# A decoder layer in float32 halves: softmax division moved behind the value product, values packed as high and low parts

**Trace summary.** How to read it: one execution, slowest core, us unless ns; L and a number is a source line. 1 busy time by engine, 2 the same in 40 slices (tenths; PEclk the granted TensorE clock), 3 DMA queues, 4 the chain that set the end, 5 groups by cost and what they waited for, 6 DMA issues and landing times. The chain is left out here.

```text
span 4335.6 us, 84574 instructions
## 1 busy us (share of the span) xinstructions
PE 3992.6 (92%) x26560; PEld 3505.3 (81%) x26560; DVE 3063.5 (71%) x7042; ACT 2710.5 (63%) x7408; POOL 2133.6 (49%) x2271
## 2 busy tenths in 40 slices
PE   5999999999999986999999999999959999999998
PEld 4888888888888875888888888888848888888887
DVE  5888888888888886777777777777744444444444
ACT  4777777777777773555555555555536666666665
POOL 5555655555555542445445445455434444444443
PEclk9999999999999997999999999999969999999999
DMA  3443334433344433444454454444421111111110
GB/s 105 99 104 87 87 88 104 107 92 87 87 97 105 103 83 115 100 127 110 104 132 108 104 131 104 114 120 104 123 86 33 38 39 44 36 36 36 41 44 32
DMA packets 156248, 379.25 MB, mean 87 GB/s; under 512 B 32212, under 2 KB 36948, under 8 KB 154388
## 3 DMA queue, kind: packets, MB, share of 16 engines
q1 hardware_dynamic: 156196, 378.60, 33.8%
HBM read 126.82 MB, written 50.86 MB: 41 GB/s over the span
## 5 line engine op out<-in xcount | busy, mean ns | idle before, releaser
L1635 DVE TENSOR_TENSOR e_diff<-e_recon_bank,e_xT 128x512 f32<-128x512 f32 x512 | 331.5, 687 | 594.7 <-PE e_recon_bank L47 585.9
L1587 ACT ACTIVATE e_diff<-e_diff,e_dcol 128x256 f32<-128x256 f32 x1024 | 508.6, 498 | 220.1 <-DVE e_diff L1635 220.0
L960 ACT ACTIVATE r_sT_hi<-r_scores 128x384 fp32r<-128x384 f32 x512 | 251.8, 492 | 514.3 <-DVE r_scores L1074 512.6
L373 ACT ACTIVATE a_prob<-a_scores,a_nmax 128x256 f32<-128x256 f32 x512 | 241.5, 472 | 291.9 <-DVE a_nmax L435 291.8
L442 DVE TENSOR_SCALAR a_prob<-a_prob,a_rden 128x256 f32<-128x256 f32 (+1 forms) x1024 | 393.6, 426 | 18.1
L45 PE MATMUL a_proj<-a_w_hi,a_xt_hi 128*128 128x512 f32 x768 | 321.9, 419 | 74.7 <-DVE a_w_lo L524 33.0
L307 POOL TENSOR_TENSOR a_rstd<-a_var,a_power 128x16 f32<-128x16 f32 x128 | 372.9, 2914 | 10.0
L1074 DVE TENSOR_TENSOR r_scores<-r_scores,r_mtab 128x256 f32<-128x256 f32 x512 | 218.4, 427 | 205.3 <-PE r_scores L1246 202.5
L1550 POOL TENSOR_TENSOR e_h_hi<-e_h,e_ones 128x256 fp32r<-128x256 f32 x256 | 158.8, 620 | 415.7 <-ACT e_h L1580 415.7
L1083 DVE TENSOR_TENSOR r_sT_lo<-r_scores,r_sT_hi 128x384 fp32r<-128x384 f32 x512 | 281.6, 550 | 109.4 <-ACT r_sT_hi L960 109.3
L45 PE MATMUL e_recon_bank<-e_h_hi,e_dec_hi 128*128 128x256 f32 x1024 | 294.3, 287 | 35.4 <-POOL e_h_lo L1552 35.4
(11 more groups left out here) (219 smaller groups left out, 14607.9 us busy)
## 6 DMA issues: line engine op xcount, KB each, us to landing
a_stack<-a_qkT_hi SPq DMA_DIRECT2D x512, 128.0 KB, 2.5
r_stack<-r_qkT_hi SPq DMA_DIRECT2D x512, 128.0 KB, 2.4
r_xbuf<-x SPq DMA_DIRECT2D x65, 512.0 KB, 5.1
a_stack<-a_qkT_lo SPq DMA_DIRECT2D x256, 128.0 KB, 2.5
r_stack<-r_qkT_lo SPq DMA_DIRECT2D x256, 128.0 KB, 2.4
a_xt_raw<-xT SPq DMA_DIRECT2D x33, 512.0 KB, 6.0
r_ct_raw<-ctxT SPq DMA_DIRECT2D x33, 512.0 KB, 4.9
a_xtok<-x SPq DMA_DIRECT2D x32, 512.0 KB, 7.2
```

Source lines behind the costliest of these rows:

```text
L373: act.activation(prob[:, slot, 0:2 * P], SB[slot % 2][:, 0:2 * P], ACT.Exp, bias=nmax[:, slot, 1:2], accum_out=den[:, slot, 1:2])
L960: act.activation(sT_hi[:, k], SB[k][:, 0:3 * P], ACT.Copy).then_inc(s_shi, 1)
L1587: last = act.activation(diff[:, k, c * T:(c + 1) * T], diff[:, k, c * T:(c + 1) * T], ACT.Square, bias=dcol[:, at:at + 1], accum_out=sq[:, ...
L1635: dve.tensor_tensor(diff[:, k], RB[k][:], xT[:, par, 2 * k:2 * k + 2].rearrange("p c t -> p (c t)"), ALU.subtract).then_inc(s_diff, 1)
```

**Starting point.**

| what | value |
|---|---|
| profiled execution, its own time | 4,337.44 us |
| span of its profile | 4,335.6 us |
| mean granted clock | 0.982 |
| busy over the span: PE, DVE, ACT, POOL | 92%, 71%, 63%, 49% |
| division of the probabilities, L442, DVE, x1024 | 393.6 us, 426 ns each |
| reciprocal, L439, DVE (500 to 1500 us) | 158 ns each, 322 times |
| low part of an output pair, L452, DVE, 32x512 | 686 ns each |
| low part of q or k, L299, POOL, 128x512 | 1,297 ns each |
| high part of q or k, L363, ACT, 128x512 | 632 ns each |
| low part of values, L430, DVE, 128x512 | 681 ns each |

**Reference program.**

```python
h, s = 16, 32
k = _ln((x @ Wk.T).reshape(b, t, h, s), kln_w, kln_b)
q = _ln((x @ Wq.T).reshape(b, t, h, s), qln_w, qln_b)
v = (x @ Wv.T).reshape(b, t, h, s)
dot = jnp.einsum('bqhs,bkhs->bhqk', q, k) / np.sqrt(s)
dot = jnp.where(causal, -jnp.inf, dot)
attn = jax.nn.softmax(dot, axis=-1)
out = jnp.einsum('bhqk,bkhs->bqhs', attn, v).reshape(b, t, e)
x = _layernorm(x + out @ Wu.T)
...
```

**Modification.** The probabilities are no longer divided; the sums of a sequence are inverted at once, spread over 32 features of each head, transposed on TensorE (eight transposes) and multiplied on the finished outputs. High and low parts of the values of a head lie side by side in one stationary tile of 65 columns (the 65th is zero), so that a head needs four matmuls and not six; ScalarE copies the lower rows of the result and VectorE adds the upper ones. High and low parts of q and k are made on VectorE (before on ScalarE and GpSimd), the low part of the output on GpSimd (before VectorE). The projections alternate between both banks, and the slots of turns, output and v projections are dealt anew. Splits of x on GpSimd move from slots 9, 11, 14, 15 to 8, 9, 11, 13.

```diff
-        v_hi = sb("v_hi", [P, 2, TT, D], F32R)
-        v_lo = sb("v_lo", [P, 2, TT, D], F32R)
+        low = sb("low", [S, 2, 2 * T])
+        v_pack = sb("v_pack", [P, 2, TT * HEADS * 2 * S + 2], F32R)
+        v_parts = [v_pack[:, par, 0:TT * HEADS * 2 * S].rearrange("p (t h s) -> p t h s", t=TT, h=HEADS) for par in range(2)]
         nmax = sb("nmax", [P, 4, 2])
-        den = sb("den", [P, 4, 2])
-        rden = sb("rden", [P, 4, 2])
+        den = sb("den", [P, 2, TT, HEADS])
+        rden = sb("rden", [P, TT, HEADS])
         prob = sb("prob", [P, 4, 3 * P])
         pT_hi = sb("pT_hi", [P, 2, 3 * P], F32R)
         pT_lo = sb("pT_lo", [P, 2, 3 * P], F32R)
-        oT_hi = sb("oT_hi", [P, 2, C, T], F32R)
-        oT_lo = sb("oT_lo", [P, 2, C, T], F32R)
+        out = sb("out", [P, 2, C, T])
+        oT_hi = sb("oT_hi", [P, C, T], F32R)
+        oT_lo = sb("oT_lo", [P, C, T], F32R)
...
-        OUT_SLOTS = {7: 0, 9: 1, 11: 2, 13: 3, 15: 4, 1: 5, 3: 6, 5: 7}
-
-
-        QK_SLOTS, QK_BANK = (0, 2, 4, 6), (0, 1, 0, 1)
-        U_SLOTS, U_BANK = (8, 10), 1
-        TURN_SLOTS, TURN_BANK = (6, 8, 9, 11), 0
-        V_SLOTS, V_BANK = (12, 14), (1, 0)
+        OUT_SLOTS = {6: 0, 8: 1, 10: 2, 12: 3, 14: 4, 0: 5, 2: 6, 4: 7}
+        SUM_SLOTS = {7: 0, 9: 1, 11: 2, 13: 3, 15: 4, 1: 5, 3: 6, 5: 7}
+
+
+        QK_SLOTS, R_SLOTS, TURN_SLOTS = (0, 2, 4, 6), (2, 4), (6, 8, 10, 12)
+        U_SLOTS, U_BANK = (10, 12), (1, 0)
+        V_SLOTS, V_BANK = (8, 14), (0, 1)
...
-            def split_qk(hj, par, g):
-                n = 2 * hj + par
-                t, qk = g // 2, g % 2
-                pool.wait_ge(s_qkhi, 4 * n + g + 1)
-                pool.tensor_tensor(qkT_lo[:, qk, :, t * P:(t + 1) * P],
-                                   qkn[:, g].rearrange("p (c t) -> p c t", c=C),
-                                   qkT_hi[:, qk, :, t * P:(t + 1) * P].bitcast(F32), ALU.subtract).then_inc(s_qklo, 1)
 
...
+            def out_lo(hj, par, k):
+                pool.wait_ge(s_ohi, 2 * (2 * hj + par) + k + 1)
+                cs = slice(2 * k, 2 * k + 2)
+                pool.tensor_tensor(oT_lo[:, cs], out[:, par, cs], oT_hi[:, cs].bitcast(F32), ALU.subtract).then_inc(s_olo, 1)
...
-                for s in range(HEADS if here else 13):
+                for s in range(HEADS if here else 15):
                     if proj and s == 0:
                         pool.wait_ge(s_v, 2 * i + 2)
                     if proj and s - 1 in QK_SLOTS:
                         normalise(*after(hj, par), QK_SLOTS.index(s - 1))
-                    if proj and s - 1 in TURN_SLOTS:
-                        split_qk(*after(hj, par), TURN_SLOTS.index(s - 1))
-                    if proj and s in (9, 11, 14, 15):
-                        split_x(hj + 1, par, (9, 11, 14, 15).index(s))
+                    if prev and s in (4, 6):
+                        out_lo(*before(hj, par), (4, 6).index(s))
+                    if proj and s in (8, 9, 11, 13):
+                        split_x(hj + 1, par, (8, 9, 11, 13).index(s))
...
-                act.activation(qkn[:, g], PB[TURN_BANK][:], ACT.Identity, bias=cols[:, 2 * qk + 1:2 * qk + 2],
+                act.activation(qkn[:, g], PB[g % 2][:], ACT.Identity, bias=cols[:, 2 * qk + 1:2 * qk + 2],
                                scale=cols[:, 2 * qk:2 * qk + 1]).then_inc(s_val, 1)
-                act.wait_ge(s_val, 4 * n + g + 1)
-                if g == 0 and later:
-                    for r in range(HC):
-                        act.wait_ge(s_stack[r], STACK * n)
-                act.activation(qkT_hi[:, qk, :, t * P:(t + 1) * P], qkn[:, g].rearrange("p (c t) -> p c t", c=C),
-                               ACT.Copy).then_inc(s_qkhi, 1)
...
+            def exponent(g, par, s):
+                slot, h = s % 4, head_of(s)
                 act.wait_ge(s_mx, g + 1)
                 act.activation(prob[:, slot, 0:2 * P], SB[slot % 2][:, 0:2 * P], ACT.Exp, bias=nmax[:, slot, 1:2],
-                               accum_out=den[:, slot, 1:2])
+                               accum_out=den[:, par, 1, h:h + 1])
                 act.activation(prob[:, slot, 2 * P:3 * P], SB[slot % 2][:, 2 * P:3 * P], ACT.Exp, bias=nmax[:, slot, 0:1],
-                               accum_out=den[:, slot, 0:1]).then_inc(s_exp, 1)
...
-            def out_hi(hj, par, p):
+            def low_rows(hj, par, p):
                 act.wait_ge(s_o, 8 * (2 * hj + par) + p + 1)
-                place, src = of_pair(oT_hi, par, p)
-                act.activation(place, src, ACT.Copy).then_inc(s_ohi, 1)
+                act.activation(low[:, p % 2], OB[p % 2][S:2 * S, :], ACT.Copy).then_inc(s_low, 1)
...
+            def qk_hi(hj, par, g, later=True):
+                n = 2 * hj + par
+                t, qk = g // 2, g % 2
+                dve.wait_ge(s_val, 4 * n + g + 1)
+                if g == 0 and later:
+                    for r in range(HC):
+                        dve.wait_ge(s_stack[r], STACK * n)
+                dve.tensor_copy(qkT_hi[:, qk, :, t * P:(t + 1) * P],
+                                qkn[:, g].rearrange("p (c t) -> p c t", c=C)).then_inc(s_qkhi, 1)
+
+            def qk_lo(hj, par, g):
+                n = 2 * hj + par
+                t, qk = g // 2, g % 2
+                dve.wait_ge(s_qkhi, 4 * n + g + 1)
+                dve.tensor_tensor(qkT_lo[:, qk, :, t * P:(t + 1) * P],
+                                  qkn[:, g].rearrange("p (c t) -> p c t", c=C),
+                                  qkT_hi[:, qk, :, t * P:(t + 1) * P].bitcast(F32), ALU.subtract).then_inc(s_qklo, 1)
...
-                dve.tensor_tensor(v_lo[:, par, t], PB[V_BANK[t]][:], v_hi[:, par, t].bitcast(F32), ALU.subtract).then_inc(s_vlo, 1)
+                dve.tensor_tensor(v_parts[par][:, t, :, S:2 * S], heads(PB[V_BANK[t]]), v_parts[par][:, t, :, 0:S].bitcast(F32),
+                                  ALU.subtract).then_inc(s_vlo, 1)
...
-            def divide(g, slot):
-                dve.wait_ge(s_exp, g + 1)
-                dve.reciprocal(rden[:, slot], den[:, slot]).then_inc(s_rden, 1)
-                dve.wait_ge(s_rden, g + 1)
-                for t, cs in ((1, slice(0, 2 * P)), (0, slice(2 * P, 3 * P))):
-                    last = dve.tensor_scalar(prob[:, slot, cs], prob[:, slot, cs], rden[:, slot, t:t + 1], None, ALU.mult)
-                last.then_inc(s_pn, 1)
+            def reciprocals(hj, par):
+                dve.wait_ge(s_exp, 16 * (2 * hj + par + 1))
+                dve.reciprocal(rden[:], den[:, par]).then_inc(s_rden, 1)
+
+            def widen(hj, par):
+                dve.wait_ge(s_rden, 2 * hj + par + 1)
+                dve.wait_ge(s_store[par], 16 * (hj + 1))
+                dve.tensor_copy(x1_sb[:, par].rearrange("p t (h s) -> p t h s", h=HEADS),
+                                rden[:].unsqueeze(3).broadcast_to([P, TT, HEADS, S])).then_inc(s_wide, 1)
 
             def prob_lo(g, k):
                 dve.wait_ge(s_phi, g + 1)
                 dve.tensor_tensor(pT_lo[:, k], PT[k][:, 0:3 * P], pT_hi[:, k].bitcast(F32), ALU.subtract).then_inc(s_plo, 1)
 
-            def out_lo(hj, par, p):
-                dve.wait_ge(s_ohi, 8 * (2 * hj + par) + p + 1)
-                (place, src), (high, _) = of_pair(oT_lo, par, p), of_pair(oT_hi, par, p)
-                dve.tensor_tensor(place, src, high.bitcast(F32), ALU.subtract).then_inc(s_olo, 1)
+            def out_sum(hj, par, p):
+                dve.wait_ge(s_low, 8 * (2 * hj + par) + p + 1)
+                rows, c = slice(S * (p // 2), S * (p // 2) + S), 2 * (p % 2)
+                dve.tensor_tensor(out[rows, par, c:c + 2].rearrange("p c t -> p (c t)"), OB[p % 2][0:S, :], low[:, p % 2],
+                                  ALU.add).then_inc(s_sum, 1)
+
+            def normalise(hj, par, k):
+                dve.wait_ge(s_rT, 2 * (2 * hj + par) + k + 1)
+                dve.wait_ge(s_sum, 8 * (2 * hj + par) + 7 + k)
+                cs = out[:, par, 2 * k:2 * k + 2].rearrange("p c t -> p (c t)")
+                dve.tensor_tensor(cs, PB[k][:], cs, ALU.mult).then_inc(s_on, 1)
+
+            def out_hi(hj, par, k):
+                dve.wait_ge(s_on, 2 * (2 * hj + par) + k + 1)
+                cs = slice(2 * k, 2 * k + 2)
+                dve.tensor_copy(oT_hi[:, cs], out[:, par, cs]).then_inc(s_ohi, 1)
...
-                for s in range(HEADS if here else 15):
+                for s in range(HEADS):
+                    if s in SUM_SLOTS and (prev or s > 5) and (here or s <= 5):
+                        out_sum(*((hj, par) if s > 5 else before(hj, par)), SUM_SLOTS[s])
+                    if prev and s - 1 in R_SLOTS:
+                        normalise(*before(hj, par), R_SLOTS.index(s - 1))
+                    if prev and s - 1 in U_SLOTS:
+                        residual(*before(hj, par), U_SLOTS.index(s - 1))
                     if here:
                         row_max(16 * (2 * hj + par) + s, s % 4)
-                    if (prev or s >= 1) and (here or s < 1):
```

(170 more changed lines are left out.)

14 lines of the change are left out of this document (6 added, 8 removed).

**Estimate beforehand.** The prediction took TensorE's order of work as the bound, with VectorE nearly as full. TensorE's saving of 95 us plus 38 us of idle time made 133 us off 4,334.7: about 4,202 us, 8 times in 10 between 4,150 and 4,265.

**Effect.** The kernel now needs 0.66% more time.

The changed kernel takes 4,365.98 us (median of 4 runs, 4,359.74 to 4,367.33) against 4,335.15 us for the kernel before on the same chip: ratio 1.0066, 95% interval 1.0053 to 1.0079. It is 30.8 us slower, where 133 us less was forecast.

The account below looks back on a forecast made before the run.

Parts of the forecast that it names:

- the wait for the stack: Attention stage, scores waiting for high and low parts of q and k: no term in the forecast sum.
- the unlikely ends: Strongest way to slower: scores or stack wait 1 us in 8 slot pairs, 256 us, about 4,458 us; slower 0.06.
- TensorE's order of work sets the pace: Attention stage: TensorE, busy 934 us of 1,000, bounds the kernel; VectorE, busy 884, is nearly as full.
- The clock: TensorE in the attention stage: granted clock 1.00 in the profile before; the forecast has no term for a change.
- TensorE's saving: Attention stage: packing saves 3.7 us a batch, eight transposes cost 0.7 us; net 3.0 us, 95 us in all.
- The idle time: TensorE in attention idles 3.3 us a batch; a third to a half goes, 1.2 us a batch, 38 us in all.
- VectorE is freed: VectorE in attention: loses division and low output parts, gains sums and other work; net some 7 us less a batch.
- The wait for the residual in the one bank: TensorE's largest wait before a projection, 39.8 us, for the residual emptying the bank both output projection halves use.

**Why the prediction was wrong.**

**Main cause.** The changed kernel is slower because the stack, the tile of q and k parts from which TensorE makes the scores, comes too late for the next sequence; no other loss of this size was found. TensorE waited 3.7 us for it in nearly every step (31 waits, 111.5 us), and behind 26 of them it worked 3.4 to 5.4 us at a granted clock of 0.50. With only the last affine step of k and the making of its high and low parts moved up in the programs of ScalarE and VectorE the kernel took 4,245.4 us, 90.7 us less than before the change and 121 us less than as changed. Issuing the three transfers of q without waiting for k alone gave 4,256.2 us. With the stack as late but TensorE kept busy by 24 products per step whose result is thrown away it took 4,315.1 us: of the 121.5 us about 55 are the clock and 66 the wait.

**The step that failed: the wait for the stack was put at nothing.** The prediction saw that the last turn (transposing) of q and k comes a slot later, but its sum has no term for it; it stood only among the unlikely ends, as 1 us for scores or stack in each of 8 slot pairs, 256 us in all. What came was one long wait a sequence, at a cost of 121.5 us in all, and it followed from a path that was not added up: turn at 1011.5, affine step at 1015.6 (behind exponentials and a copy in ScalarE's order), low part of k done at 1019.1 (behind sum, residual and maxima in VectorE's), six issues at 0.64 us, 2.5 us to land. From the turn to the start of the scores that makes 13.4 us, where TensorE came for them after 9.7 us. Before the change the path took 10.7 us, and TensorE came after 13.7 us, so the group lay ready for 3.0 us. Of the 6.7 us between that margin and the wait, 2.7 us are the longer path and 4.0 us the earlier demand: the turn stands a slot later, and the slots behind it are shorter.

**"TensorE's order of work sets the pace" held only with the stack on time.** As changed, TensorE's own work fell and the time rose. With the stack on time the kernel gained 90.7 us.

**The clock was left out.** The prediction took 1.00 throughout. Behind an idle time of 3.7 us the clock mostly fell to 1.2 GHz, and work that needs 0.23 us a product took 0.43 us. In the kernel with q's transfers issued early, whose wait was 1.6 us, and in the one whose wait of 3.7 us was filled but for 0.9 us, it stayed at 2.4 GHz through the whole stretch from 500 to 1500 us, with DMA equally busy. The Trainium skill, TensorE: Matmul & The Clock Gate, Part 1, has TensorE's clock drop to that lower level when it has stood idle. The trace agrees behind 26 of the 30 waits of 3.6 to 3.8 us (0.50), and behind the other four the clock stayed at 1.00.

**TensorE's saving was right in kind and undersized.** Forecast: 3.7 us a sequence for packing less 0.7 us for eight transposes. By the starts, the products of a head take 0.64 us before (1009.49 to 1010.13) and 0.37 us after (1014.78 to 1015.15), 4.3 us a sequence; four of the transposes take 0.36 us, eight 0.7 us, as forecast: net 3.6 us. The term missed is that the last product of 128 columns got cheaper too: 0.07 us to the next start, 0.11 before. That this comes from loading 65 columns and not 128 (135 ns each in the trace, 190 ns before) is argued; no run changed the width alone. The Trainium skill, TensorE: Matmul & The Clock Gate, section "LDWEIGHTS (loading the stationary operand)", puts the time of a load in ns at its columns divided by 1.2, as an estimate 107 ns for 128 columns and 54 ns for 65. The distances here agree with that, the durations of the loads in the trace are longer.

**The idle time did not fall.** Forecast: 1.2 us less a sequence, since VectorE is freed and the banks alternate. VectorE was freed (795 us busy of 1,000 with the stack on time, before 884, or 6.5 us a sequence less where 7 were forecast), but with the stack's wait removed TensorE idled 88.5 us of 1,000, 4.2 us a sequence (340 heads in 1,000 us, 21.3 sequences), against 3.3 before. The wait for the residual in the one bank, 39.8 us, went; in its place stand waits for ScalarE's affine step (40.0 us), for the normalised outputs (19.7 us), the residual ahead of a turn (13.2 us) and the variance ahead of the transposed reciprocals (12.1 us). An attempt to take those for the affine step away, by putting ScalarE's affine step ahead of its copies and VectorE's sums behind its maxima, halved them and cost 70 us elsewhere. So this much came: 3.5 us a sequence by TensorE's busy time (46.4 to 42.9) less 0.9 us of more idle time is 2.6 us, 83 us in 32 sequences, near the 90.7 us measured without the late stack. The rest of the distance to the 30.8 us lost is the late stack.

**What to carry to other kernels.**

When a change moves a producer a slot later, write out its whole path to the consumer, with each engine's program order, the issue of every transfer and its landing, and compare it with the slack in the trace; the engine that is not the bottleneck decides it. Shorten the work of the bounding engine and the deadline comes nearer as well: here it came 4.0 us nearer, with the turn a slot later, and the path itself grew by 2.7 us. If a wait of a few microseconds cannot be avoided on TensorE, look at the granted clock behind it in every step and not in one.

**What the runs showed that was not expected.**

- A wait that brings the clock down costs nearly as much again: 55 us for the clock beside 66 us for the wait. Filling 2.8 us of it with work that is thrown away made the kernel 55 us faster.
- The same wait of 3.6 to 3.8 us brought the clock down in 26 steps and left it at 1.00 in four. A single step would have given 4.5 us or more at half speed for all 31, about 70 us, where 54 us were lost.
- Short waits were nearly free: 0.8 us in each step of the kernel before (26 us in all) cost 3.9 us, hardly clear of nothing; 1.6 us in each step (about 50 us in all) cost 10.8 us against the kernel without it. The time taken back showed up as other waits when the first was removed (20.9 us of 31.6 us per 1,000).
- The conversion of 128 x 512 outputs to their high part on VectorE took 918 ns on average (L478), the same form on q and k 440 ns (L422). The mean hides two values: in each of the 20 steps from 500 to 1500 us the first half of the outputs took 0.42 us with GpSimd idle, and the second 1.43 to 1.45 us while GpSimd made the low part of the first half:

```profile
1044.54 1.30 POOL L311 TENSOR_TENSOR a_oT_lo<-a_out,a_oT_hi 128x512 fp32r<-128x512 f32 x1
...
1044.66 1.45 DVE L478 CAST a_oT_hi<-a_out 128x512 fp32r<-128x512 f32 x1
```

  The conversions of q and k that began near the end of such a GpSimd subtraction, or beside its splits of x, took 0.45 to 0.48 us. No run parted the two engines, so the cause is not shown.
